# Attention and expert block on 8 cores: another order and arithmetic for the front, value weights in row halves, row groups and query weights split later

## The chip, the cores and the metric

One Trainium2 chip. The program runs on 8 cores, each with its own batch element of the input and all weights; the cores exchange nothing. The time is the device time of the slowest core in microseconds (us). The time before is the median of 3 runs, 299.64 us (299.29 to 299.82).

## What is computed

Per batch element, x has 256 tokens and ctx 1601 rows, both 128 wide. The reference, cut to what matters:

```python
lat = layer_norm(norm(x), ln2_w, ln2_b) * (1 + cond) + cond       # 256 x 128
kv_in = concat(layer_norm(ctx, ln1_w, ln1_b), lat)                 # 1857 x 128
q, (k, v) = lat @ Wq.T, split(kv_in @ Wkv.T)                       # 16 heads of 64
x = x + softmax(q @ k.T / 8) @ v @ Wo.T
y = norm(x)
top 2 of 16 logits y @ router.T; gates = sigmoid(top)
x = x + sum_e w_e * down_e(silu(gate_e(y)) * up_e(y)) + shared(y)  # 16 experts + 2 shared units
```

## The kernel before

**Factoring.** Keys are never formed. With t1, t2, t2k (128 x 128 matrices that fold a layer norm's weight and bias) the query of a head is carried through the key weights: g = t' Wk' q, so a score is a normalised row times g. Likewise the value weights and output weights of each head are multiplied beforehand into m_all, and then with t1 and t2 into m1 (context) and m2 (latents).

**Precision.** A product in f32 is made of fp32r passes: each operand is split into a high part (rounded to fp32r) and a low part (the rest), and `split_product` issues low*high, high*high and high*low. The high part is a copy, on ScalarE mostly; the low part a subtraction, for the big tiles on GpSimd. A plain f32 matmul costs two records of the trace.

**Order of work.** Every engine has an order of its own that is written out by hand, with semaphores between them. In the front, x and ctx are normalised row by row (rows_in; tile 0 and 1 are tokens, 2 to 14 context), turned by TensorE (`turn_rows`) and copied to cols_hi and cols_in; `weigh` forms g of the first pair of heads; 16 products of g with the columns (`maxima`) go through three banks of PSUM, misc, and VectorE reduces each to row maxima (`maximum`); the negated maximum goes into row 0 of g (`shift`). Between the maxima stand the value weight products (`value_weights`).

**Body.** Then come 8 pairs of heads with 15 row tiles each. I count tiles through all pairs, n = 15 p + k. For each tile TensorE computes `scores(n)` three tiles ahead (LEAD) of `values(n)`; ScalarE takes two exponentials of the scores (`exps`: p in f32, p_hi in fp32r), GpSimd subtracts to p_lo, and `values` adds into o_ps. Exponential n waits for the low part of n - 3. `slot_uses(p)` names what goes between the tiles: queries and g of later pairs, the 16 maxima of the next pair, the projection `final` of the pair before. At the tiles in SPLIT_AT, from tile 3 of pair 1 on, ScalarE copies one expert unit from its raw load to its high part (`split_high`), directly behind `exps(n + 3)` of that step, and GpSimd makes its low part behind p_lo of the same number.

**The loads.** SyncE issues x, two halves of ctx, then wv, wo_t, wk_t, wq_t; ScalarE issues small constants and the first pair's wk and wq. The raw expert units use the same SBUF space again: eight late units lie over wo_t, wv and wq_raw, two batches of five units over rows_in. So SyncE waits before it issues them, and one wait stands behind the other:

```python
sp.wait_ge(value_copied, VALUE_PARTS)
sp.wait_ge(wq_split, 1)
sp.dma_start(late_raw ... units READY..)          # 1536 KB
sp.wait_ge(cols_split, COL_CHUNKS); sp.wait_ge(rows_split, len(GROUPS))
sp.dma_start(first_raw ... units 0..4)            # 960 KB, weights_in
```

The query weights of the other seven pairs are split in the front: VectorE copies wq_hi (896 columns), GpSimd subtracts wq_lo and sets wq_split. The rows are split in four GROUPS of 5, 5, 3 and 2 tiles, high parts on ScalarE, low parts on GpSimd (`L478`), all in the front.

## Time and profile before

| | before |
|---|---|
| median of 3 runs | 299.64 us (299.29 to 299.82) |
| the profiled execution, own time | 300.99 us |
| its span, slowest core (core 3) | 299.2 us |
| spans of the cores | 295.7 to 299.2 us |
| DVE, ACT and POOL busy, share of the span | 65%, 65%, 68% |
| first scores(0) on TensorE, core 3 | 34.43 us |

The profile is of one execution; PE is TensorE, DVE VectorE, ACT ScalarE, POOL GpSimd, SP SyncE. All times below count from the start of the span. A row of a timeline has start, duration, engine, line, operation and its operands, a count where several are merged, and in brackets how long the engine had been idle and what released it. The buffer early holds all raw loads, keys_split the split rows and columns, projections the split wq and wk.

### The profile page before, as it was taken

What the parts mean: (1) busy time and instruction counts of PE and PEld (TensorE: products, weight loads), DVE (VectorE), ACT (ScalarE), POOL (GpSimd) and SP (SyncE); (2) the same over time, 40 slices, a digit from 0 to 9 for tenths busy, and PEclk for the clock granted to TensorE, in tenths of its full rate; (3) what the DMA queues carried; (4) which work ended last, traced back from release to release, by engine and by line L of the source; (5) the groups of instructions that cost most, each with busy time, mean ns of one, the idle gap of its engine ahead of it and who ended that gap; (6) DMA issues with size and microseconds to landing.
All of it is one profiled execution on the core that took longest, in us unless ns stands there. A gap on an engine that the chain in (4) does not pass through costs nothing.

```text
span 299.2 us, 4472 instructions; the slowest of 8 cores (295.7 to 299.2 us)
## 1 busy us (share of the span) xinstructions
PE 283.1 (95%) x1467; PEld 231.8 (77%) x1467; DVE 195.9 (65%) x435; ACT 194.2 (65%) x392; POOL 203.6 (68%) x214
## 2 busy tenths in 40 slices
PE   6699899989999998999999999999999999978996
PEld 4476587758888886788888878887888788658995
DVE  3687875784578657875686578668657417347563
ACT  3695696548666855785677568756866797634552
POOL 3388396437787754978777877776888979713553
PEclk9999999999999999999999999999999999999887
DMA  7701710000000000300000000000000000000000
GB/s 167 243 2 43 231 70 2 0 0 0 2 0 0 3 1 0 97 37 0 2 1 0 0 3 0 0 3 0 0 2 0 0 3 0 1 0 0 3 2 18
DMA packets 2405, 7.02 MB, mean 23 GB/s; under 512 B 525, under 2 KB 1230, under 8 KB 2254
## 3 DMA queue, kind: packets, MB, share of 16 engines
q1 hardware_dynamic: 1806, 6.53, 7.4%
q10 hardware_dynamic: 576, 0.20, 0.3%
q8 instruction: 12, 0.20, 0.3%
q14 instruction: 11, 0.09, 0.1%
HBM read 6.60 MB, written 0.13 MB: 22 GB/s over the span
## 4 chain that ended last, share of the span: by engine, by line
PE 82%; DVE 6%; ACT 3%; DMA 3%; issue 3%; POOL 2%; ACTq 0%; DVEq 0%; POOLq 0%
PE score L1047 10%; PE score L1049 10%; PE score L1048 10%; PE o_ps L1047 9%; PE o_ps L1049 9%; PE o_ps L1048 9%; PE misc L1118 7%; DMA early<-in_wq_t 3%; PE misc L1181 2%; PE misc L1180 2%; PE o_ps L1069 2%; DVE part_max L797 1%; PE misc L1078 1%; PE misc L1047 1%; PE misc L1104 1%
## 5 line engine op out<-in xcount | busy, mean ns | idle before, releaser
L495 POOL TENSOR_TENSOR p_lo<-p,p_hi 128x512 fp32r<-128x512 f32 (+1 forms) x116 | 150.6, 1302 | 56.9 <-ACT p_hi L574 47.4
L573 ACT ACTIVATE p<-score 128x512 f32<-128x512 f32 (+1 forms) x120 | 72.3, 602 | 68.3 <-PE score L1049 68.0
L797 DVE TENSOR_REDUCE part_max<-misc 128x1 f32<-128x464 f32 (+1 forms) x128 | 76.4, 636 | 29.6 <-PE misc L1118 27.3
L574 ACT ACTIVATE p_hi<-score 128x512 fp32r<-128x512 f32 (+1 forms) x120 | 71.7, 598 | 0.0
L1047 PE MATMUL o_ps<-p_hi,keys_split 128*128 128x512 f32 (+1 forms) x120 | 49.0, 408 | 0.4 <-POOL p_lo L495 0.3
L1047 PE MATMUL score<-g_hi,keys_split 128*128 128x512 f32 (+1 forms) x120 | 47.8, 398 | 1.1 <-DVE g_hi L808 1.0
L1049 PE MATMUL score<-g_lo,keys_split 128*128 128x512 f32 (+1 forms) x120 | 47.4, 395 | 0.0
L1049 PE MATMUL o_ps<-p_lo,keys_split 128*128 128x512 f32 (+1 forms) x120 | 47.4, 395 | 0.0
L1048 PE MATMUL o_ps<-p_hi,keys_split 128*128 128x512 f32 (+1 forms) x120 | 47.2, 393 | 0.0
L1048 PE MATMUL score<-g_hi,keys_split 128*128 128x512 f32 (+1 forms) x120 | 47.2, 393 | 0.0
L1118 PE MATMUL misc<-keys_split,g_hi 128*128 128x464 f32 x96 | 34.2, 408 | 1.2 <-DVE projections L764 1.0
L1047 PEld LDWEIGHTS score<-g_hi,keys_split 128*128 128x128 f32 (+1 forms) x120 | 22.1, 184 | 7.0 <-issue 1.9
L1049 PEld LDWEIGHTS score<-g_lo,keys_split 128*128 128x128 f32 (+1 forms) x120 | 22.1, 184 | 6.0
L1048 PEld LDWEIGHTS score<-g_hi,keys_split 128*128 128x128 f32 (+1 forms) x120 | 22.2, 185 | 5.8
L1049 PEld LDWEIGHTS o_ps<-p_lo,keys_split 128*128 128x128 f32 (+1 forms) x120 | 22.5, 187 | 5.2
L1047 PEld LDWEIGHTS o_ps<-p_hi,keys_split 128*128 128x128 f32 (+1 forms) x120 | 22.6, 188 | 3.8 <-POOL p_lo L495 1.5
L1048 PEld LDWEIGHTS o_ps<-p_hi,keys_split 128*128 128x128 f32 (+1 forms) x120 | 22.7, 189 | 2.5 <-issue 0.2
L1118 PEld LDWEIGHTS misc<-keys_split,g_hi 128*128 128x128 f32 x96 | 17.7, 188 | 7.7 <-issue 1.7
L517 POOL TENSOR_TENSOR p_lo<-p,p_hi 128x256 fp32r<-128x256 f32 x17 | 12.3, 733 | 9.6 <-ACT p_hi L707 7.8
L764 DVE TENSOR_TENSOR g_lo<-misc,g_hi 128x512 fp32r<-128x512 f32 x16 | 10.3, 687 | 9.8 <-ACT g_hi L535 9.7
L1227 PE MATMUL o_ps<-filler 128*128 128x512 f32 x46 | 13.7, 443 | 1.4 <-DVE filler L855 1.4
L772 DVE CAST q_hi<-misc 64x256 fp32r<-64x256 f32 x28 | 11.8, 422 | 4.2 <-PE misc L1049 3.9
(231 smaller groups left out, 477.0 us busy)
## 6 DMA issues: line engine op xcount, KB each, us to landing
early<-in_units SPq DMA_DIRECT2D x2, 960.0 KB, 5.6
early<-in_units SPq DMA_DIRECT2D x1, 1536.0 KB, 7.5
early<-in_ctx SPq DMA_DIRECT2D x2, 384.0 KB, 5.7
early<-in_wv SPq DMA_DIRECT2D x1, 512.0 KB, 7.3
early<-in_wo_t SPq DMA_DIRECT2D x1, 512.0 KB, 9.3
early<-in_wk_t SPq DMA_DIRECT2D x1, 448.0 KB, 10.0
early<-in_wq_t SPq DMA_DIRECT2D x1, 448.0 KB, 10.5
x_in<-in_x SPq DMA_DIRECT2D x1, 128.0 KB, 2.2
```

What stands on the lines that cost most here:

```text
L495: nc.gpsimd.tensor_tensor(p_lo[0:k, n % RP, :], p32[0:k, n % R32, :], p_hi[0:k, n % RP, :].bitcast(F32), ALU.subtract).then_inc(lows_done, 1)
L517: nc.gpsimd.tensor_tensor(hidden_lo[:, u % RH, :], hidden[:, u % RH, :], hidden_hi[:, u % RH, :].bitcast(F32), ALU.subtract).then_inc(low_ ...
L573: nc.scalar.activation(p32[0:k, n % R32, :], score[0:k, n % SBANKS, :], ACT.Exp)
L574: nc.scalar.activation(p_hi[0:k, n % RP, :], score[0:k, n % SBANKS, :], ACT.Exp).then_inc(exps_done, 1)
L764: ins = nc.vector.tensor_tensor(dst, src, hi.bitcast(F32), ALU.subtract)
L772: ins = nc.vector.tensor_copy(q_hi[rows, SX * h:SX * h + SX], misc[HEAD[h], i, 0:SX])
L797: nc.vector.tensor_reduce(part_max[:, j // 4, j % 4:j % 4 + 1], misc[:, i, 0:width], AX.X, ALU.max).then_inc(emptied[i], 1)
L1047: mm(dst, lo, x_hi, start=start, stop=False)
L1048: mm(dst, hi, x_hi, start=False, stop=False)
L1049: return mm(dst, hi, x_lo, start=False, stop=stop)
L1118: return mm(m[:, 0:MAXW], lhs(0), cols_hi[:, SX + MAXW * c:SX + MAXW * (c + 1)], start=True, stop=True)
L1227: mm(o_ps[:, bank, :], filler[:, 0:P], filler[:], start=True, stop=True)
```

## The change

What it does, by engine:

- **Loads.** The first pair's wk and wq and the constants are one tensor, head, 261 columns, loaded first by ScalarE. wv and wo_t come in halves of four pairs, each with its semaphore.
- **First pair.** Keys, query and g of pair 0 are plain f32 matmuls of first_wk, first_wq and lat_t (`first_weigh`, with the two row halves of the contraction for the two heads); wq, q, wk of pair 0 are not split. Only g is split.
- **Rows.** GpSimd normalises five of the context rows (POOL_ROWS), VectorE one, ScalarE seven as before. Context statistics no longer wait for the latents.
- **Maxima.** Columns are cut at 512, 1024 and 1439, and run column part by column part, so that the first eight need the first two turned groups alone. Late rows are turned ahead of maximum 7. Products of the value weights of the last pairs stand behind maxima 4 and 5, products with t1 in halves behind maxima 8 to 13, the last behind `shift(0)`. Maxima 1 to 4 carry a filler matmul.
- **Fillers.** `keep_busy` 9, 2, 4 and 2 in place of 10, 8, 6 and 7.
- **Pair 0.** ScalarE copies the last t1 product behind the first three exponentials and row groups 2 and 3 at tiles 1 and 2; GpSimd subtracts row groups 1, 2 and 3 behind low parts 2, 5 and 7. The high part of query 2 moves from VectorE to ScalarE.
- **Query weights.** Two of the seven others are split in the front (wq_split 1, 256 columns). The other five, 640 columns, are copied by VectorE at tile 1 of pair 1 and subtracted by GpSimd behind low part 21 (KT + 6), which completes wq_split; SyncE waits for 2.

The core of the diff (removed lines of ScalarE's, VectorE's and TensorE's old order are left out):

```diff
-MAXW = COLS // 4 // 2 * 2
-MAXR = -(-(SC - 3 * MAXW) // 2) * 2
+EARLY_COLS = 1024
+LATE_MAX = -(-(COLS - EARLY_COLS) // 4) * 2
+MAX_COLS = [(0, EARLY_COLS // 2), (EARLY_COLS // 2, EARLY_COLS), (EARLY_COLS, EARLY_COLS + LATE_MAX), (COLS - LATE_MAX, COLS)]
...
-DVE_ROWS = [range(LATS + 3, LATS + FULL // 2), range(LATS + FULL // 2, KT - 4)]
+DVE_ROWS = range(LATS + 3, LATS + 4)
+POOL_ROWS = [range(LATS + 4, LATS + FULL // 2), range(LATS + FULL // 2, KT - 4)]
...
-BUSY = (10, 8, 6, 7)
+BUSY = (9, 2, 4, 2)
+TURN_LATE_AT = 7
+OTHERS_WQ_LOW = KT + 6
+VALUE_PRODUCTS_AFTER = {4: range(0, 2), 5: range(2, 4)}
+VALUE_HALVES = range(8, 14)
+PADDED = range(1, 5)
+EARLY_WQ = 3
+ROWS_LOW = {1: 2, 2: 5, 3: 7}
+ROWS_HIGH = {2: 1, 3: 2}
...
-FIRST = [("lat",), ("wk", 0, 0), ("wk", 1, 0), ("q", 0), ("g", 0, 0), ("g", 0, 1)]
+FIRST = [("wk", 0, 0), ("lat",), ("q", 0), ("wk", 1, 0), ("g", 0, 0), ("g", 0, 1)]
...
-            sp.dma_start(wv[:, :, :], a["wv"]).then_inc(value_in, 16)
-            sp.dma_start(wo_t[:, :, :], a["wo_t"]).then_inc(value_in, 16)
+            for g in range(2):
+                part = slice(PAIRS // 2 * g, PAIRS // 2 * (g + 1))
+                sp.dma_start(wv[:, part, :], a["wv"][:, part, :]).then_inc(value_in[g], 16)
+                sp.dma_start(wo_t[:, part, :], a["wo_t"][:, part, :]).then_inc(value_in[g], 16)
...
             sp.wait_ge(value_copied, VALUE_PARTS)
-            sp.wait_ge(wq_split, 1)
+            sp.wait_ge(wq_split, 2)
             sp.dma_start(late_raw[:, :, :], a["units"][:, READY:UNITS, :]).then_inc(late_in, 16)
...
+                for k in POOL_ROWS[h]:
+                    ins = nc.gpsimd.tensor_scalar(rows_in[:, k, 1:D], rows_in[:, k, 1:D], mean[:, k:k + 1], rstd[:, k:k + 1],
+                                                  ALU.subtract, ALU.mult)
+                ins.then_inc(pool_rows, 1)
+            i, n = TURNS.taken(("lat",))
+            pool.wait_ge(emptied[i], n)
+            nc.gpsimd.tensor_tensor(lat_lo[:], lat_t[:], lat_hi[:].bitcast(F32), ALU.subtract).then_inc(lat_done, 1)
...
-            pool.wait_ge(others_wq_high, 1)
-            nc.gpsimd.tensor_tensor(wq_lo[:, P:], wq_raw[:, P:], wq_hi[:, P:].bitcast(F32), ALU.subtract).then_inc(wq_split, 1)
...
+            pool.wait_ge(others_wq_high, 1)
+            early_wq = slice(P, EARLY_WQ * P)
+            nc.gpsimd.tensor_tensor(wq_lo[:, early_wq], wq_raw[:, early_wq], wq_hi[:, early_wq].bitcast(F32), ALU.subtract).then_inc(wq_split, 1)
+            def rows_low(g):
+                lo, hi = GROUPS[g]
...
+            rows_low(0)
...
+                for g in range(1, len(GROUPS)):
+                    if n == ROWS_LOW[g]:
+                        rows_low(g)
+                if n == OTHERS_WQ_LOW:
+                    pool.wait_ge(others_wq_high, 2)
+                    nc.gpsimd.tensor_tensor(wq_lo[:, EARLY_WQ * P:], wq_raw[:, EARLY_WQ * P:], wq_hi[:, EARLY_WQ * P:].bitcast(F32),
+                                            ALU.subtract).then_inc(wq_split, 1)
...
-            act.dma_start(vec_t[:, :], a["vec_t"]).then_inc(vec_in, 16)
-            act.dma_start(wk_t[:, 0:P], a["wk_t"][:, 0:P]).then_inc(first_wk_in, 16)
-            act.dma_start(wq_raw[:, 0:P], a["wq_t"][:, 0:P]).then_inc(first_wq_in, 16)
+            act.dma_start(head[:, :], a["head"]).then_inc(head_in, 16)
...
+                elif u == ("q", 2):
...
+            first_keys_out(0)
             i, n = TURNS.turn(("lat",))
             act.wait_ge(affine_done, 1)
             act.wait_ge(filled[i], n)
+            for dst, signal in ((lat_t, lat_set), (lat_hi, emptied[i])):
+                nc.scalar.activation(dst[:], misc[:, i, 0:SX], ACT.Identity, scale=q_affine[:, 0:1], bias=q_affine[:, 1:2]).then_inc(signal, 1)
+            take(("q", 0), lambda m: [(first_q, m[:, 0:SX])])
+            first_keys_out(1)
             act.wait_ge(rstd_done, 2)
             normalise(0)
+            first_weighed_high()
+            for j in range(2):
+                cols_high_copy(j)
+            for j in range(2):
+                value_weights_out(j)
+            for j in range(2):
+                cols_copy(j)
             act.wait_ge(rstd_done, 3)
             normalise(1)
+            value_weights_out(2)
+            for j in range(2, COL_CHUNKS):
+                cols_high_copy(j)
+            value_weights_out(3)
+            for j in range(2, COL_CHUNKS):
+                cols_copy(j)
+            value_weights_out(4)
+            act.wait_ge(wq_in, 16)
+            nc.scalar.activation(wq_hi[:, P:EARLY_WQ * P], wq_raw[:, P:EARLY_WQ * P], ACT.Copy).then_inc(others_wq_high, 1)
+            rows_high(0)
+            value_weights_out(5)
+            fold(t2, lat_w[:], lat_b[:], t2_done)
+            value_weights_out(6)
+            rows_high(1)
             for n in range(LEAD):
                 exps(n)
+            value_weights_out(7)
...
+                    for g in (2, 3):
+                        if (p, k) == (0, ROWS_HIGH[g]):
+                            rows_high(g)
...
+                    if p == 1 and k == 1:
+                        dve.wait_ge(wq_in, 16)
+                        nc.vector.tensor_copy(wq_hi[:, EARLY_WQ * P:], wq_raw[:, EARLY_WQ * P:]).then_inc(others_wq_high, 1)
...
+            def value_products(g, quarters):
+                if quarters[0] == 0:
+                    pe.wait_ge(value_in[g], 32)
+                    if g:
+                        pe.wait_ge(value_copied, 2)
+                        pe.wait_ge(cols_copied, 2)
+                for n in quarters:
+                    for o in range(2):
+                        ins = mm(value_bank(2 * g + o)[:, n * P:n * P + P], wv[HEAD[o], 4 * g + n, :], wo_t[HEAD[o], 4 * g + n, :], start=True, stop=True)
+                        if n == 3:
+                            ins.then_inc(value_multiplied, 1)
+            def value_weights(j, half=None):
+                if half != 1:
+                    pe.wait_ge(value_copied, j - 1 if j < 2 * VALUE_PARTS else j)
+                quarters = range(4) if half is None else range(2 * half, 2 * half + 2)
+                t, part = divmod(j - VALUE_PARTS, VALUE_PARTS)
+                ins = mm(value_bank(j)[:, quarters[0] * P:quarters[-1] * P + P], (t1, t2)[t][:],
+                         m_all[:, 4 * part + quarters[0]:4 * part + quarters[-1] + 1, :], start=True, stop=True)
+                if half != 0:
+                    ins.then_inc(value_multiplied, 1)
...
+                if p == 0:
+                    use(("q", 0), lambda m: mm(m[:, 0:SX], first_wq, lat_t[:], start=True, stop=True))
+                    return
...
+            def first_weigh():
+                banks = [TURNS.turn(("g", 0, h)) for h in range(2)]
+                written(("q", 0))
+                for i, n in banks:
+                    pe.wait_ge(emptied[i], n)
+                for s in range(2):
+                    written(("wk", s, 0))
+                    for h, (i, n) in enumerate(banks):
+                        ins = mm(misc[:, i, SX * s:SX * s + SX], first_keys[s][HEAD[h], :], first_q[HEAD[h], :], start=True, stop=True)
+                        if s == 1:
+                            ins.then_inc(filled[i], 1)
...
+            pe.wait_ge(head_in, 16)
             pe.wait_ge(t1_done, 1)
             keys(0, 0)
             keep_busy(BUSY[1])
+            pe.wait_ge(rows_ready, 1)
+            use(("lat",), turned(lambda n: normed2[:, n, :], LATS))
+            keep_busy(BUSY[2])
+            pe.wait_ge(lat_set, 1)
+            queries(0)
+            keep_busy(BUSY[3])
             pe.wait_ge(t2k_done, 1)
             keys(1, 0)
+            first_weigh()
+            value_products(0, range(4))
             pe.wait_ge(token_rows, 1)
             pe.wait_ge(dve_rows, 1)
             pe.wait_ge(act_rows, 1)
             turn_rows(0)
+            pe.wait_ge(pool_rows, 1)
             turn_rows(1)
             for _, _, j in FIRST_MAX:
+                if j == TURN_LATE_AT:
+                    pe.wait_ge(ones_set, 1)
+                    pe.wait_ge(pool_rows, 2)
+                    pe.wait_ge(act_rows, 2)
+                    pe.wait_ge(value_copied, 1)
+                    turn_rows(2)
+                    turn_rows(3)
+                if j % 4 == 0:
+                    pe.wait_ge(cols_high, j // 4 + 1)
+                maxima(0, j, j in PADDED)
+                if j in VALUE_PRODUCTS_AFTER:
+                    value_products(1, VALUE_PRODUCTS_AFTER[j])
+                if j in VALUE_HALVES:
+                    value_weights(VALUE_PARTS + VALUE_HALVES.index(j) // 2, VALUE_HALVES.index(j) % 2)
             shift(0)
+            value_weights(2 * VALUE_PARTS - 1)
```

Where instructions go, as they stand in the engines' queues. GpSimd before, from the end of the front into pair 1; L466 is the split of wq, L472 and L478 those of columns and rows, L495 p_lo, L501 an expert unit's low part:

```order
L466 TENSOR_TENSOR projections<-early,projections 128x896 [waits others_wq_high]
L472 TENSOR_TENSOR keys_split<-early,keys_split 128x512 [waits cols_copied] x3
L472 TENSOR_TENSOR keys_split<-early,keys_split 128x321 [waits cols_copied]
L478 TENSOR_TENSOR keys_split<-early,keys_split 128x640 [waits high_set] x2
L477 TENSOR_TENSOR keys_split<-early,keys_split 65x128 [waits high_set]
...
L495 TENSOR_TENSOR p_lo<-p,p_hi 128x512 [waits values_done,exps_done] x9
L501 TENSOR_TENSOR first_split<-early,first_split 128x384 [waits first_high]
```

GpSimd after; the nine p_lo in one row are those of tiles 13 to 21:

```order
L502 TENSOR_TENSOR keys_split<-early,keys_split 128x640 [waits high_set]
...
L519 TENSOR_TENSOR p_lo<-p,p_hi 128x512 [waits values_done,exps_done] x3
L501 TENSOR_TENSOR keys_split<-early,keys_split 65x128 [waits high_set]
L502 TENSOR_TENSOR keys_split<-early,keys_split 128x256
L519 TENSOR_TENSOR p_lo<-p,p_hi 128x512 [waits values_done,exps_done] x2
...
L519 TENSOR_TENSOR p_lo<-p,p_hi 65x512 [waits values_done,exps_done]
L519 TENSOR_TENSOR p_lo<-p,p_hi 128x512 [waits values_done,exps_done] x9
L526 TENSOR_TENSOR projections<-early,projections 128x640 [waits others_wq_high]
L532 TENSOR_TENSOR first_split<-early,first_split 128x384 [waits first_high]
```

The split of 640 columns of wq has moved from ahead of the columns to behind the low part of tile 21, directly ahead of the first expert unit.

ScalarE after, at tiles 20 to 22 (L606 and L607 are the two exponentials, L616 is `split_high`), and SyncE after:

```order
L606 ACTIVATE p<-score 128x512 [waits values_done,lows_done,scores_done]
L607 ACTIVATE p_hi<-score 128x512
L616 ACTIVATE first_split<-early 128x384 [waits weights_in]
L606 ACTIVATE p<-score 128x512 [waits values_done,lows_done,scores_done]
L607 ACTIVATE p_hi<-score 128x512
```

```order
L407 DMA early<-in_wq_t 128x896
L408 DMA router_t<-in_router_t 128x16
L412 DMA early<-in_units 128x3072 [waits wq_split,value_copied]
L418 DMA early<-in_units 128x1920 [waits rows_split,cols_split]
L418 DMA early<-in_units 128x1920 [waits units_split]
```

On these two engines nothing of this has moved: ScalarE's first copy of a unit stands behind the exponentials of tile 21, and SyncE issues the late units ahead of the first batch, before as after; what has changed is the number that SyncE waits for.

## Rows read from the trace of the kernel before

**Rows 1.** page of the profile: busy time of each engine and its share of the span.

```profile
PE 283.1 (95%) x1467; PEld 231.8 (77%) x1467; DVE 195.9 (65%) x435; ACT 194.2 (65%) x392; POOL 203.6 (68%) x214
```

**Rows 2.** busy time by stretch, core 3.

```profile
core 3: us, PE busy (x) PEld busy (x) DVE busy (x) ACT busy (x) POOL busy (x), PEclk, DMA share, GB/s
...
34.40:68.90 34.50, 32.69 (x149) 24.44 (x150) 25.53 (x49) 21.70 (x42) 20.42 (x21) 1.00 0.09 29
68.90:255.00 186.10, 184.88 (x941) 154.08 (x940) 124.11 (x235) 131.02 (x250) 143.25 (x116) 1.00 0.02 6
```

**Rows 3.** chain of waits that ended last, first 60 us (start, us, what).

```profile
1.65 8.15 DMA early<-in_wq_t
```

**Rows 4.** timeline of VectorE, first 66 us (start, us, line, operation).

```profile
6.89 1.26 DVE L746 BATCH_NORM_STATS2 stats<-early 128x6 f32<-128x128 f32 x6 [1.49 <-DMA early<-in_ctx]
...
29.04 3.76 DVE L797 TENSOR_REDUCE part_max<-misc 128x1 f32<-128x464 f32 x6 [0.43 <-PE misc L1118]
...
59.53 1.72 DVE L772 CAST q_hi<-misc 64x256 fp32r<-64x256 f32 x4
```

**Rows 5.** timeline of GpSimd, first 46 us.

```profile
10.51 0.20 POOL L447 TENSOR_TENSOR shrunk<-shrunk,rstd 128x6 f32<-128x6 f32 x1
...
15.83 0.63 POOL L454 TENSOR_SCALAR t<-ident,lat_w 128x128 f32<-128x128 f32 x1
...
25.84 1.54 POOL L478 TENSOR_TENSOR keys_split<-early,keys_split 128x640 fp32r<-128x640 f32 x1
...
36.59 7.57 POOL L495 TENSOR_TENSOR p_lo<-p,p_hi 128x512 fp32r<-128x512 f32 x6 [1.86 <-ACT p_hi L574]
```

**Rows 6.** timeline of ScalarE, first 46 us.

```profile
13.16 1.26 ACT L614 ACTIVATE early<-early,shrunk,rstd 128x127 f32<-128x127 f32 x3
...
18.67 1.09 ACT L535 ACTIVATE g_hi<-misc 128x512 fp32r<-128x512 f32 x2
...
33.19 0.41 ACT L657 ACTIVATE keys_split<-early 128x256 fp32r<-128x256 f32 x1
...
45.19 0.60 ACT L573 ACTIVATE p<-score 128x512 f32<-128x512 f32 x1 [0.32 <-PE score L1049]
```

**Rows 7.** timeline of TensorE, first 42 us.

```profile
14.84 1.06 PE L1085 MATMUL score<-ident,early 128*128 128x128 f32 x8 [0.55 <-DVE early L756]
...
20.71 1.16 PE L1066 MATMUL o_ps<-early 64*128 64x128 f32 x8
...
34.43 0.47 PE L1047 MATMUL score<-g_hi,keys_split 128*128 128x512 f32 x1 [0.97 <-DVE g_hi L808]
```

**Rows 8.** DMA issues: operation, queue, count, KB each, median us from issue to landing.

```profile
early<-in_units SPq DMA_DIRECT2D x2, 960.0 KB, 5.6
early<-in_units SPq DMA_DIRECT2D x1, 1536.0 KB, 7.5
...
early<-in_wv SPq DMA_DIRECT2D x1, 512.0 KB, 7.3
...
x_in<-in_x SPq DMA_DIRECT2D x1, 128.0 KB, 2.2
```

**Rows 9.** timeline of SyncE's DMA queue, whole span.

```profile
2.65 0.35 SPq L388 DMA_DIRECT2D early<-in_wv  x1
...
27.64 0.33 SPq L396 DMA_DIRECT2D early<-in_units  x1
```

**Rows 10.** timeline of ScalarE, 76 to 92 us.

```profile
79.17 0.52 ACT L583 ACTIVATE first_split<-early 128x384 fp32r<-128x384 f32 x1
```

**Rows 11.** timeline of GpSimd, 76 to 92 us.

```profile
79.36 1.29 POOL L495 TENSOR_TENSOR p_lo<-p,p_hi 128x512 fp32r<-128x512 f32 x1 [0.52 <-ACT p_hi L574]
```

**Rows 12.** timeline of TensorE, 77 to 96 us.

```profile
85.96 0.40 PE L1047 MATMUL score<-g_hi,keys_split 128*128 128x512 f32 x1
```

**Rows 13.** core 1, three stretches around its idle TensorE (columns as in rows 2).

```profile
9.00:12.00 3.00, 0.00 (x0) 0.00 (x0) 0.73 (x3) 1.92 (x6) 1.07 (x3) 0.96 0.90 275
12.20:15.10 2.90, 2.86 (x9) 2.56 (x10) 2.80 (x21) 2.38 (x8) 0.89 (x1) 0.50 0.34 127
```

235 lines of the change are left out of this document (99 added, 136 removed).

## Prediction

> **What bounds the kernel now.** I read the busy shares first, then the stretches, then the chain of waits, then the timelines around each place that the change touches. TensorE is busy for 95% of the span [rows 1]. From the first scores at 34.43 [rows 7] to 68.90 it idles 1.8 us, and in the 186 us after that 1.2 us [rows 2]. So whatever the front saves ends up in the total, and whatever stops TensorE later is paid in full, since no slack absorbs it.
>
> The front, 34.43 us long, is a different matter: there the chain runs over the arrival of the first query weights (issued 1.65, in at 9.80, [rows 3]), over ScalarE and VectorE preparing and splitting latents and keys, and then over 16 row maxima.
>
> **The front, step by step (core 3).** The new order takes the small weights in one load with the first constants, multiplies the first pair in plain f32 without splitting, and so takes the 9.80 arrival off the chain. What is late next is the context:
> - Statistics of the first half start at 6.89 as now [rows 4]: x and the new joint load of 134 KB go ahead of it, in place of x and two small loads of 130 KB beside it. The inverse roots are done at 10.7 [rows 5]. ScalarE then normalises three rows, 1.26 us, and copies the two products g_hi, 1.09 us [rows 6]: 13.1.
> - Beside it the first value products need the first halves of two weights. As many bytes go ahead of them as ahead of the end of wv now, which is issued at 2.65 [rows 9] and lands 7.3 us later [rows 8], 10.0; I take 10.2. Four products are eight records and 1.16 us, the last record's end included [rows 7]; the eight take 2.2: 12.4. The two groups of turned rows take 1.06 us [rows 7], 13.4, and the copy of their columns waits on ScalarE for g_hi: 13.7. The first maxima bank is full at 14.0, and VectorE, which has then written g_lo, begins at 14.1.
> - Sixteen maxima at 0.627 us each (six in 3.76 us, [rows 4]) are 10.0 us; the new column cuts, 512 and 418 wide, add up to the same columns. Between the fifth and the eighth I count 1.6 us of stalls: the second value products and the turned late rows stand in TensorE's queue there, and ScalarE has two weight copies, two column copies and four rows ahead of them. GpSimd's part of the late rows, a power and three rows at 0.63 us [rows 5], ends by 16 and is hidden. So the last maximum ends at 25.7. The last weight product lies between shift and scores where VectorE is busy anyway.
> - From the last maximum to the first scores is 1.6 us now (29.04 + 3.76 to 34.43, [rows 4, 7]). With 0.3 us for the late product: first scores at 27.6. **Saved: 6.8 us.** The ends: 8 us if the context comes a microsecond earlier, 5 us if the value products run at TensorE's half clock (their 2.2 us become 4.4).
>
> **The start of pair 0.** Work that stood in the front is now in ScalarE's queue among the exponentials: one weight copy (0.6 us pitched at 0.5) and three copies of row groups (0.3, 0.2 and 0.3 us of pitch by the 0.41 us of a 256 wide one, [rows 6]), 1.3 us. I count 0.6 us that ScalarE had to spare up to 45.19, half of it the 0.32 us of that row. The next keys' low parts, and with them the products g of pair 1, come **0.7 us** late. GpSimd gets three row groups, 1.5 us for the 640 wide one, between low parts at 1.26 us each [rows 5]; by my count the low part for the fourth values is ready 0.3 us before it is wanted, so this costs nothing, or up to 1 us if I am off by a step. Moving the third query's high part from VectorE (1.72 us, [rows 4]) to ScalarE, idle there, takes about **0.4 us** out of the wait for the second shift.
>
> **The late split of the query weights.** This is the large term. SyncE issues the load of the late experts when wq_split is complete, and the load of the first batch of experts behind it. Now the first of the two is issued at 27.64 [rows 9], and their 7.5 and 5.6 us [rows 8] are over long before ScalarE copies unit 0 at 79.17, directly behind the exponential of tile 21 (tiles counted from 0 over all pairs, [rows 10]). After the change the second wq_split comes from GpSimd behind the low part of that same tile 21. So ScalarE stands in its queue waiting for a load that is issued only after GpSimd has followed ScalarE's last exponential. What follows, in the times of the trace of before:
> - the low part of tile 21 starts at 79.36, behind its exponential, and ends at 80.6 [rows 11]; the 640 wide split takes 1.54 us, by the row group of that width [rows 5]: 82.2. SyncE then waits for nothing else, and issues the late load at once and the batch 0.4 us later.
> - Landing of the batch after 82.2. The late load alone took 7.5 us, a batch alone 5.6 [rows 8]. Low end: both run side by side, 0.4 + 5.6 = 6.0. High end: one after the other with everything paid twice, 13.1. Both go through SyncE's queue, but not all of a batch's 5.6 us is transfer: a load of 128 KB takes 2.2 us [rows 8], most of which a queued load can overlap. So I take 7.5 + 5.6 - 2.2 = 10.9: 93.1.
> - ScalarE copies unit 0, 0.5 us [rows 10], and does exponential 22, 1.1 us: 94.7. TensorE runs on until the scores of tile 25, which need it and started at 85.96 [rows 12]. It is stopped for 8.7 us.
> - What comes with it: exponentials 22 to 24 and their low parts were three tiles ahead and are now none ahead, about 0.6 us of waits at 1.29 us per low part [rows 11]. After a shorter idle stretch core 1 shows TensorE's clock falling to half, 1.2 GHz, for the 2.9 us that follow [rows 13]; half of that less what the waits hide is 0.5 us. **Lost: 9.8 us**, between 4.9 (low end) and 12.
>
> A rule that weighs on this: the Trainium skill, page "DMA: Bandwidth & Descriptors", section "Queues, rings and completion order", says that one engine's descriptors of a ring are taken in ring order. By it the batch waits for the whole late load and the loss is near 9.8; were the loads side by side it would be 4.9. No run here has the two loads queued together.
>
> **Sum.** -6.8 + 0.7 - 0.4 + 9.8 = +3.3 us. The profiled execution took 300.99 us with a span of 299.2, so it would be 304.3 there; the median of the runs shown is 1.35 us lower, 299.64, and 302.9 follows.
>
> **Rivals.**
> - **The two loads share the queue** (faster). The batch lands 6.0 us after 82.2, the stop is 3.8 us and the loss 4.9: 298.0. The point from which the sign turns is a landing 7.6 us after the first issue. For it: the load rates in the rows are those of one load each, and nothing shows them together. Against: both are on SyncE's queue, and 1536 KB go ahead of 960. Chance 0.10.
> - **No stop at all** (faster). If the copy of unit 0 did not have to wait for the load, only the front and pair 0 count (-6.5): 293.1. The order of the rows in the queues speaks against it, and I find no other issue of that load. Chance 0.07.
> - **The front gives less** (slower). The value products fall into a half clock stretch on the slow cores, since the new order has 17 filler matmuls ahead of the maxima in place of 31; core 1 shows such a fall already [rows 13]. The front saves 5 us or less and the stop stays: 304.7 to 306. Chance 0.13.
> - **Forecast**: front and stop as above, 0.70. Its own range is 300.5 to 305. The last stage holds no changed instruction.
>
> **How the numbers follow.** What a measurement of this kernel can tell from no change is 0.2%, 0.6 us. Faster by more than that (under 299.04): the first two rivals, 0.17, and 0.01 of the forecast's tail: 0.18. Within it: 0.06, where both ends of the stop meet. Slower: 0.76. The range 297.5 to 306 takes in the rival at 298.0 and the weak front, and leaves out the case without a stop and the tails.
>
> **What would show it.** Right: first scores near 27.6; the unit loads issued near 75.5 (82.2 less the 6.7 gained); ScalarE idle for 13 us ahead of its first copy to first_split, released by the DMA; TensorE idle for some 9 us ahead of the scores of tile 25 and at half clock behind it; the later pairs shifted by a constant. Wrong: a copy of unit 0 that waits less than 8 us, first scores later than 29.5 or earlier than 26, or a pair 0 that loses over 2 us.

## The result, and the profile of the changed kernel

**321.74 us** (four executions, 321.43 to 322.24) against 299.47 (299.25 to 299.82) of the kernel before: a ratio of 1.0743, interval 1.0720 to 1.0766. The sign was forecast, the size was not: 302.9 with a range up to 306.

The steps first. On core 3, the core of the rows ahead of the prediction, and on core 0, TensorE's timeline answers to [rows 7] and [rows 12] (start, duration, and in brackets the idle time before):

```profile
core 3 of [0, 1, 2, 3, 4, 5, 6, 7], span 317.5 us
...
26.56 0.47 PE L1102 MATMUL score<-g_hi,keys_split 128*128 128x512 f32 x1
...
85.66 0.80 PE L1102 MATMUL score<-g_hi,keys_split 128*128 128x512 f32 x1 [7.54 <-ACT p_hi L607]
```

```profile
core 0 of [0, 1, 2, 3, 4, 5, 6, 7], span 319.6 us
...
27.68 0.47 PE L1102 MATMUL score<-g_hi,keys_split 128*128 128x512 f32 x1
...
87.79 0.79 PE L1102 MATMUL score<-g_hi,keys_split 128*128 128x512 f32 x1 [8.59 <-ACT p_hi L607]
```

The first scores come 7.9 us earlier than the 34.43 of [rows 7] on core 3. The stop is there, 7.54 us on core 3 and 8.59 on core 0 (6.8 to 8.7 over the eight cores), ahead of the scores of tile 25. Its cause, on core 0: GpSimd's late split, SyncE's two loads, their landings (the last two rows, us from issue to landing), and ScalarE's copy of unit 0, where [rows 10] had no wait at all:

```profile
72.50 1.29 POOL L519 TENSOR_TENSOR p_lo<-p,p_hi 128x512 fp32r<-128x512 f32 x1 [0.57 <-ACT p_hi L607]
73.74 1.55 POOL L526 TENSOR_TENSOR projections<-early,projections 128x640 fp32r<-128x640 f32 x1
```

```profile
75.39 0.33 SPq L412 DMA_DIRECT2D early<-in_units  x1
75.81 0.39 SPq L418 DMA_DIRECT2D early<-in_units  x1
```

```profile
86.25 0.52 ACT L616 ACTIVATE first_split<-early 128x384 fp32r<-128x384 f32 x1 [13.82 <-DMA early<-in_units]
```

```profile
early<-in_units SPq DMA_DIRECT2D x1, 1536.0 KB, 8.6
early<-in_units SPq DMA_DIRECT2D x1, 960.0 KB, 10.4
```

What the prediction does not have stands in the stretches behind the stop. Core 3, TensorE alone (the columns are busy time, matmul records, granted clock, DMA share, GB/s):

```profile
core 3: us, PE busy (x), PEclk, DMA share, GB/s
27.00:75.00 48.00, 46.27 (x226) 1.00 0.00 1
75.00:87.00 12.00, 4.46 (x18) 0.84 0.63 213
87.00:94.00 7.00, 7.00 (x31) 0.78 0.00 0
94.00:130.00 36.00, 35.27 (x166) 0.81 0.03 6
130.00:190.00 60.00, 60.00 (x270) 0.81 0.04 14
190.00:250.00 60.00, 60.00 (x271) 0.81 0.00 1
250.00:280.00 30.00, 29.62 (x135) 0.97 0.00 1
280.00:319.00 39.00, 32.16 (x236) 1.00 0.02 4
```

From 94 us to about 255 the granted clock is 0.81 of full, on all eight cores; in [rows 2] it is 1.00 up to 255. The stretch from 250 to 280 us holds both: the clock is back at 1.00 from about 256 us on, with TensorE as busy as before (29.62 of 30 us). One line of the page of the changed kernel shows it (core 0, tenths of full by fortieths of the span):

```profile
PEclk9999999999668888888888888888888899999999
```

The same line of the page of the kernel before (core 3) shows that level too, but only at its end:

```profile
PEclk9999999999999999999999999999999999999887
```

What that costs is read best from ScalarE, whose rows hold all 120 exponentials. The first exponential of pair 3 and that of pair 4, core 3, changed kernel:

```profile
132.04 0.60 ACT L606 ACTIVATE p<-score 128x512 f32<-128x512 f32 x1 [0.49 <-PE score L1104]
163.44 0.60 ACT L606 ACTIVATE p<-score 128x512 f32<-128x512 f32 x1 [0.49 <-PE score L1104]
```

The same two of the kernel before:

```profile
126.56 0.60 ACT L573 ACTIVATE p<-score 128x512 f32<-128x512 f32 x1 [0.31 <-PE score L1049]
154.26 0.60 ACT L573 ACTIVATE p<-score 128x512 f32<-128x512 f32 x1 [0.31 <-PE score L1049]
```

A pair takes 31.40 us at 0.81 and 27.70 at 1.00: 11.8% less work in a microsecond. (TensorE's matmul records say 10.8%, 541 in the 120 us from 130 to 250 against 941 in the 186.1 us of [rows 2], but a trace can lack some of them.) By the starts of the exponentials, core 3 loses and gains as follows, beside what the prediction had for the same stage:

| core 3, us | before | changed | changed less before | of it in this stage | forecast |
|---|---|---|---|---|---|
| exponential 0 | 35.43 | 27.52 | -7.9 | -7.9 | -6.8 |
| exponential 21 | 78.19 | 70.24 | -8.0 | 0.0 | +0.3 |
| exponential 30 | 95.34 | 97.33 | +2.0 | +9.9 | +9.8 |
| exponential 105 | 236.96 | 257.08 | +20.1 | +18.1 | 0 |
| exponential 119, the last | 258.93 | 279.06 | +20.1 | 0.0 | 0 |
| end of the span | 299.2 | 317.5 | +18.3 | -1.8 | 0 |

The 18.1 us are the stage at 0.81. The 1.8 us of the last stage come back because it ran at 1.00 here, and at 0.82 on core 3 from 276 to 298 us before. Core 0, the slowest, ended another 2.1 us later: its first scores came 1.1 us later than core 3's and its stop was 1.1 us longer. So the missing 19 us are nearly all a clock, not a wait. Cores of the same occasion that kept their clock show it too: in the changed kernel's second execution cores 2 and 3 had a mean clock of 0.98 to 0.99 and ended at 299.0 and 301.8 us, the other six, at 0.89, at 316.8 to 320.1; in the third, cores 0, 1, 6 and 7 had 0.98 to 0.99 and ended at 297.9 to 300.8.

The same two kernels were therefore set beside each other on four more occasions (the first runs of experiments 1, 2, 4 and 5 were made on the chip of the third occasion, without the changed kernel beside them):

| occasion | before, us | changed, us | changed less before |
|---|---|---|---|
| first | 299.47 | 321.74 | +22.3 |
| second | 301.43 | 304.27 | +2.8, ratio 1.0105 (1.0071 to 1.0140) |
| third, cores 0 to 3 only | 298.4 | 303.4 | +5.0 |
| fourth | 304.87 | 307.48 | +2.6 |
| fifth | 306.19 | 309.22 | +3.0 |

Where a table or a text below says "cores 0 to 3 only", cores 4 to 7 had a mean clock near 0.9 in every kernel, the kernel before too, so the number is the span of the slowest of cores 0 to 3, its median over the executions, and lacks the 1.8 us that lie around a span and are in every expected time; on the fourth and fifth occasion cores 0 to 3 had the lower clock (0.94 to 0.98, against 0.96 to 1.00 of cores 4 to 7), in all kernels alike, so no ratio is drawn there. By the spans of cores 4 to 7 alone, the fourth occasion gives +3.2 us.

On the second occasion, core 3, the same stretches of the same kernel:

```profile
core 3: us, PE busy (x), PEclk, DMA share, GB/s
...
87.00:94.00 7.00, 7.00 (x33) 0.87 0.00 0
94.00:130.00 36.00, 35.27 (x174) 0.92 0.08 28
130.00:190.00 60.00, 60.00 (x310) 1.00 0.00 1
190.00:250.00 60.00, 60.00 (x302) 1.00 0.00 1
```

The clock falls to 0.81 here too, but for some 15 us between 100 and 120, and is back at 1.00 on this core for the other pairs, with 612 records in the same 120 us. The stop is that of the first occasion (core 0):

```profile
85.41 0.52 ACT L616 ACTIVATE first_split<-early 128x384 fp32r<-128x384 f32 x1 [13.78 <-DMA early<-in_units]
```

```profile
86.96 0.79 PE L1102 MATMUL score<-g_hi,keys_split 128*128 128x512 f32 x1 [8.54 <-ACT p_hi L607]
```

### The profile page after: what moved, and what is told of

It is laid out like the page before. It is cut to its first block and busy times, and to the rows that moved or that the text cites. A ratio compares the mean times of both kernels' runs of the same rounds, so it can differ in the third digit from the quotient of the medians.

```text
span 319.6 us, 4452 instructions; the slowest of 8 cores (316.0 to 319.6 us)
## 1 busy us (share of the span) xinstructions
PE 299.2 (94%) x1462; PEld 249.8 (78%) x1462; DVE 191.4 (60%) x419; ACT 192.4 (60%) x388; POOL 207.8 (65%) x222
## 5 line engine op out<-in xcount | busy, mean ns | idle before, releaser
L606 ACT ACTIVATE p<-score 128x512 f32<-128x512 f32 (+1 forms) x120 | 72.1, 601 | 80.6 <-PE score L1104 80.0
L858 DVE TENSOR_REDUCE part_max<-misc 128x1 f32<-128x418 f32 (+1 forms) x128 | 76.7, 638 | 48.2 <-PE misc L1201 34.9
L607 ACT ACTIVATE p_hi<-score 128x512 fp32r<-128x512 f32 (+1 forms) x120 | 71.6, 597 | 0.0
L1102 PE MATMUL score<-g_hi,keys_split 128*128 128x512 f32 (+1 forms) x120 | 51.2, 426 | 8.8 <-ACT p_hi L607 8.6
L1102 PE MATMUL o_ps<-p_hi,keys_split 128*128 128x512 f32 (+1 forms) x120 | 52.1, 434 | 0.4 <-POOL p_lo L519 0.3
L1104 PE MATMUL score<-g_lo,keys_split 128*128 128x512 f32 (+1 forms) x120 | 50.7, 422 | 0.0
L1103 PE MATMUL score<-g_hi,keys_split 128*128 128x512 f32 (+1 forms) x120 | 50.7, 422 | 0.0
L1103 PE MATMUL o_ps<-p_hi,keys_split 128*128 128x512 f32 (+1 forms) x120 | 50.4, 420 | 0.0
L1104 PE MATMUL o_ps<-p_lo,keys_split 128*128 128x512 f32 (+1 forms) x120 | 50.4, 420 | 0.0
L1102 PEld LDWEIGHTS score<-g_hi,keys_split 128*128 128x128 f32 (+1 forms) x120 | 24.6, 205 | 15.8 <-ACT p_hi L607 9.0
L1201 PE MATMUL misc<-keys_split,g_hi 128*128 128x418 f32 (+1 forms) x96 | 35.0, 430 | 0.9 <-DVE projections L818 0.7
L1103 PEld LDWEIGHTS score<-g_hi,keys_split 128*128 128x128 f32 (+1 forms) x120 | 24.6, 205 | 5.7
L1102 PEld LDWEIGHTS o_ps<-p_hi,keys_split 128*128 128x128 f32 (+1 forms) x120 | 25.1, 210 | 3.7 <-POOL p_lo L519 1.5
L1103 PEld LDWEIGHTS o_ps<-p_hi,keys_split 128*128 128x128 f32 (+1 forms) x120 | 25.1, 209 | 2.7 <-issue 0.2
L1201 PEld LDWEIGHTS misc<-keys_split,g_hi 128*128 128x128 f32 x96 | 20.3, 212 | 6.0 <-DVE projections L818 1.2
L532 POOL TENSOR_TENSOR first_split<-early,first_split 128x384 fp32r<-128x384 f32 x10 | 10.0, 1004 | 11.5 <-ACT first_split L616 11.5
```

What stands on the lines that cost most here:

```text
L532: nc.gpsimd.tensor_tensor(w_lo(u), w_raw(u), w_hi(u).bitcast(F32), ALU.subtract).then_inc(units_split, 1)
L606: nc.scalar.activation(p32[0:k, n % R32, :], score[0:k, n % SBANKS, :], ACT.Exp)
L607: nc.scalar.activation(p_hi[0:k, n % RP, :], score[0:k, n % SBANKS, :], ACT.Exp).then_inc(exps_done, 1)
L858: nc.vector.tensor_reduce(part_max[:, part, c:c + 1], misc[:, i, 0:width], AX.X, ALU.max).then_inc(emptied[i], 1)
L1102: mm(dst, lo, x_hi, start=start, stop=False)
L1103: mm(dst, hi, x_hi, start=False, stop=False)
```

## The experiments

The theory at the start: the late split stops TensorE on all cores, and the stop and the common start behind it bring the 0.81. The rival: the new front brings it, with or without a stop.

**1. The late load second.** The changed kernel, SyncE's two loads in the other order.

```diff
-            sp.wait_ge(value_copied, VALUE_PARTS)
-            sp.wait_ge(wq_split, 2)
-            sp.dma_start(late_raw[:, :, :], a["units"][:, READY:UNITS, :]).then_inc(late_in, 16)
             ...
             for u in range(0, READY, BATCH):
                 if u:
+                    sp.wait_ge(value_copied, VALUE_PARTS)
+                    sp.wait_ge(wq_split, 2)
+                    sp.dma_start(late_raw[:, :, :], a["units"][:, READY:UNITS, :]).then_inc(late_in, 16)
                     sp.wait_ge(units_split, u)
```

> Edit: the changed kernel, with one thing moved: SyncE issues the first batch of units before the load of the late units, so that ScalarE's first copy of a unit no longer waits behind the late split of the query weights. In the changed kernel's profile ScalarE idles 13.82 us for that load, TensorE then 8.59 us before the scores of tile 25, and from 95 to 250 us its granted clock is 0.81, where it was 1.00 before. Theory A (the stop is the cause of both, of the idle time and of the clock of 0.81 behind it): no idle time of over 1 us on TensorE between 70 and 95 us, granted clock 1.00 up to the experts' stage, and about 293 us (291.5 to 294.5), the 299.5 of the kernel before less the 6 to 7 that the first scores come earlier. Theory B (the clock of 0.81 comes from the new front, and would come without the stop): no stop, but a clock of 0.81 over some 150 us, and about 310 us (306 to 314).

Cores 0 to 3 only: 292.9 us, 5.3 under the 298.2 of the kernel before; with the 1.8 us, 294.7, at the upper edge of theory A's 294.5. No stop; but the clock did fall to 0.81 for 10 to 20 us from 72 us on, which the theory had not said. The whole chip needed the second occasion:

> Edit: as in the first run of this kernel, SyncE issues the first batch of units before the load of the late units. There cores 0 to 3 ended at 291.1 to 293.4 us, with no stop and a clock of 0.81 over 10 to 20 us from 72 us. Theory A: no stop, and on an undisturbed chip about 293 us (291.5 to 296). Theory B (the new front brings the long 0.81): 310 us or more, on all cores.

295.07 us against 301.43, ratio 0.9789 (0.9749 to 0.9830). The batch is issued at 41.85 on core 3, long before it is wanted, and ScalarE copies unit 0 without a wait:

```profile
41.85 0.33 SPq L418 DMA_DIRECT2D early<-in_units  x1
73.94 0.33 SPq L416 DMA_DIRECT2D early<-in_units  x1
```

```profile
70.38 0.59 ACT L607 ACTIVATE p_hi<-score 128x512 fp32r<-128x512 f32 x1
70.86 0.53 ACT L616 ACTIVATE first_split<-early 128x384 fp32r<-128x384 f32 x1
```

```profile
27.00:75.00 48.00, 46.22 (x225) 0.99 0.07 21
75.00:95.00 20.00, 20.00 (x93) 0.88 0.23 79
95.00:130.00 35.00, 33.78 (x176) 1.00 0.09 29
130.00:250.00 120.00, 120.00 (x604) 1.00 0.00 1
```

(The stretches are core 0's.) TensorE is busy in all of 75 to 95, where the changed kernel stops. So the stop costs 304.27 less 295.07, 9.2 us, and a fall to 0.81 can come without any stop. Theory B's 310 us did not come either; but as the changed kernel beside it had no long fall on this occasion, that does not clear the new front of the long fall of the first.

**2. The late split alone**, on the kernel before with its old front. Not shown: VectorE's copy in the front is cut to the same 256 columns, and TensorE waits for the late part ahead of the queries of pair 3.

```diff
-            nc.gpsimd.tensor_tensor(wq_lo[:, P:], ...).then_inc(wq_split, 1)
+            nc.gpsimd.tensor_tensor(wq_lo[:, early_wq], ...).then_inc(wq_split, 1)
             ...
+                if n == OTHERS_WQ_LOW:
+                    pool.wait_ge(others_wq_high, 2)
+                    nc.gpsimd.tensor_tensor(wq_lo[:, EARLY_WQ * P:], ...).then_inc(wq_split, 1)
             ...
-            sp.wait_ge(wq_split, 1)
+            sp.wait_ge(wq_split, 2)
             ...
+                    if p == 1 and k == 1:
+                        nc.vector.tensor_copy(wq_hi[:, EARLY_WQ * P:], wq_raw[:, EARLY_WQ * P:]).then_inc(others_wq_high, 1)
```

> Edit: the kernel before, with the late split of the query weights alone (256 columns early, the rest copied by VectorE in pair 1 and its low part by GpSimd six tiles into the pair, with SyncE's load of the late units behind it); the front is the old one. Theory A (stop, then a clock of 0.81 behind it): a stop of 7 to 9 us near 88 to 94 us, a granted clock of 0.81 from near 100 us for some 150 us, and about 328 us (322 to 332), that is the changed kernel's 321.7 and the 6 to 7 of the old front. Theory B (the clock belongs to the new front): the stop alone, a clock of 1.00 behind it, and about 309 us (307 to 312).

Cores 0 to 3 only: 309.9 us, 11.7 over the kernel before, in the median of six executions. In one of the six, cores 0 to 3 had a mean clock of 0.90 to 0.92, against 0.96 to 0.99 in the others, and ended at 316.5 to 323.1 us; in another, cores 4 to 7 had 0.81 to 0.82 in place of their 0.89 and ended at 334.7 to 338.6. So a long fall can come with the old front, which theory B rules out. On the second occasion:

> Edit: as in the first run of this kernel, the kernel before with the late split of the query weights alone. There cores 0 to 3 ended at 303 to 311 us in five of six executions, with a stop of TensorE near 85 to 95 us. Theory A: on an undisturbed chip 0.81 behind the stop on most cores, and 322 to 332 us. Theory B (0.81 belongs to the new front): about 309 us, clock 1.00.

311.63 us, ratio 1.0342 (1.0304 to 1.0381), +10.2 us, and neither 0.81 over 150 us nor theory A's 322 to 332 us; B's +9.5 is near. The clock was not 1.00 behind the stop, as B has it: 0.81 from about 109 to 124 us on core 0, a short fall, and another from about 78 to 90, ahead of the stop. As the changed kernel had only a short one there too, this run does not part the two theories on the long fall. The stop, with the old front (core 0):

```profile
93.51 0.79 PE L1056 MATMUL score<-g_hi,keys_split 128*128 128x512 f32 x1 [7.13 <-ACT p_hi L581]
```

The parts now nearly add up: -6.4 for the front (experiment 1), +10.2 for the late split, +3.8 together, +2.8 measured.

**3. The changed kernel again**, beside the runs of experiments 1, 2 and 4.

> Edit: none, the changed kernel again, beside the two that follow on the same chip. In the four runs before this one the cores of one die ran at mean clocks of 0.89 to 0.91 in every kernel, the kernel before among them, so that only cores 0 to 3 tell the kernels apart there (spans of 291 to 293 us for the late load second, 303 to 311 for the late split alone, 297 to 302 with the stop filled, 295 to 299 for the kernel before). Theory A (the stop brings the 0.81, by the pair of cores and not by the kernel's every run): cores that stay at 1.00 end at 298 to 302 us, as cores 2, 3 and cores 0, 1, 6, 7 did in two of the changed kernel's first runs; cores that fall to 0.81 end at 316 to 320; about 321.7 us where the chip is undisturbed. Theory B (the 0.81 of the first runs was that chip's and not the kernel's): about 302 us.

304.27 us, as in the table; theory B's 302 is nearer than A's 321.7. Three more occasions were taken, to find a chip that holds the fall:

> Edit: none, the changed kernel beside the three that follow, on another occasion. On its first occasion it took 321.7 us (from 95 to 255 us six to eight of its cores at 0.81), on the second 304.3 us (0.81 for 10 to 20 us only, at 105 and 135), against 299.5 and 301.4 of the kernel before. Theory A (how long a fall of the clock to 0.81 lasts is a matter of the chip and occasion, the stop only sets it off): one of the two again, 303 to 306 or 318 to 323 us, with the same issue times of the loads (near 75.5) and the same idle time of TensorE (7 to 9 us) in either. Theory B (the first occasion was no property of the kernel at all): 303 to 306 us, as the kernel before at 0.98 to 1.00.

> Edit: none, the changed kernel beside the two that follow. So far 321.7 us on its first occasion (0.81 from 95 to 255 us on six to eight cores), 304.3 on the second, and on the third, where the kernel before itself had one die at 0.9, its cores 0 to 3 ended at 303.4 in the median run. Theory A (the stop sets off a fall whose length belongs to the chip and occasion): 303 to 306, or 318 to 323 us where a fall lasts, seen then in the experts' stage of the kernel before as well (at 0.81 up to its end). Theory B (the first occasion was none of the kernel's doing): 303 to 306 us.

> Edit: none, the changed kernel, on one more occasion, in search of the lasting fall. Theory A (set off by the stop, its length that of the chip and occasion): 0.5 to 1 per cent above the kernel before, or 318 to 323 us where a fall lasts. Theory B (the first occasion was none of the kernel's doing): 0.5 to 1 per cent above the kernel before.

None of the three gave it again. The times are in the table.

**4. TensorE busy in the stop.** The changed kernel with 36 matmuls ahead of the scores of tile 25, which nothing reads; first with constants, then with the operands of score products.

```diff
+                    if (p, k) == (1, 7):
+                        i, turn = TURNS.turn(("max", 2, 12))
+                        pe.wait_ge(emptied[i], turn)
+                        for _ in range(FILL):
+                            mm(misc[:, i, :], filler[:, 0:P], filler[:], start=True, stop=True)
```

> Edit: the changed kernel, with 36 matmuls of TensorE's filler (constant operands) ahead of the scores of tile 25, in the place where TensorE stands idle for 8.59 us; they compute nothing that is used. The loads and ScalarE's wait are untouched. Theory A1 (what brings the 0.81 is that TensorE goes idle and starts again): the stop stays, about 8 us long, TensorE's clock is 1.00 in and behind it, and about 301 us (299 to 304). Theory A2 (the 0.81 comes when real products start again on all cores at once, whatever TensorE did in the meantime): 0.81 over some 150 us as in the changed kernel, and about 320 us (317 to 323).

> Edit: as in the first run of this kernel, 36 matmuls of constant operands in the place of TensorE's idle time. There cores 0 to 3 ended at 297.3 to 299.6 us with a clock of 1.00 in every window of 5 us from 0 to 290. Theory A1 (TensorE's idle time and its start again bring the long 0.81): about 301 us on an undisturbed chip, clock 1.00. Theory A2 (the start of real products on all cores does): about 320 us, 0.81 from 95 us on.

> Edit: as the run that filled the stop with 36 matmuls, but with the operands of real score products (context columns by the query's high part) in place of constants; they compute nothing that is used. With constants it took 303.3 us on the second occasion, 1.0 less than the changed kernel, and its clock was 1.00 behind the stop on cores 0 to 3. Theory A1 (it is the idle time and the start again that bring the fall behind the stop): the same 303 us and a clock of 1.00 from 85 to 130 us on most cores. Theory A3 (constant operands spared the supply, which real ones do not): falls to 0.81 at 85 to 110 us again, and 304 to 306 us.

Constants: 300.9 us on cores 0 to 3 at first (kernel before 298.2), and on the second occasion 303.30 us, ratio 1.0060 (1.0036 to 1.0085), 1.0 us under the changed kernel beside it. ScalarE waits as long as before; only TensorE's idle time is gone, and with it half clock and fall (core 0):

```profile
85.81 0.52 ACT L617 ACTIVATE first_split<-early 128x384 fp32r<-128x384 f32 x1 [13.81 <-DMA early<-in_units]
```

```profile
75.00:95.00 20.00, 19.41 (x88) 1.00 0.37 128
95.00:130.00 35.00, 33.80 (x175) 1.00 0.09 29
```

So of the stop's 9.2 us about 1 is the clock behind TensorE's idle time, in the time of the slowest core. That is a lower end: the slowest cores of the filled kernel were among cores 4 to 7, which had short falls all the same (0.82 from 105 to 110 us on core 5). On cores 0 to 3 the filling gave back 2.5 us (302.3 to 299.75). Core 0 of the two profiles splits it: from exponential 22 to 30 12.02 us against 11.26, the half clock, and from 30 to 45 32.46 against 31.22, the short fall: 0.8 and 1.2 us. The other 7 to 8 are the wait itself. Theory A2's 320 us were not tested, as the changed kernel beside it had no long fall either.

Real products did the same on cores 0 to 3 in four of six executions (mean clock 0.99 to 1.00, 300.1 us in the median). In the other two cores 0 to 3 ran at a mean clock of 0.87 and 0.86 and ended at 322.7 and 323.7 us, which neither theory had: a long fall by its mean (only the profiled execution, one of the four, has a trace), and 36 matmuls filled the place where TensorE would have been idle.

**5. A shorter stop.** The changed kernel, the late split three tiles earlier.

```diff
-OTHERS_WQ_LOW = KT + 6
+OTHERS_WQ_LOW = KT + 3
...
-                    if p == 1 and k == 1:
+                    if p == 1 and k == 0:
```

> Edit: the changed kernel, with the late split of the query weights three tiles earlier (GpSimd's low part at tile 19 of the order in place of 22, VectorE's copy one tile earlier), so that the loads are issued some 5 us earlier. Expected of the stop: 2 to 4 us in place of 8.59. Theory C (any stop of over about a microsecond on all cores brings the clock of 0.81): about 315 us (312 to 318), the 321.7 less the 5 to 6 us of the stop. Theory D (a short stop does not): a clock of 1.00 and about 295.5 us (294 to 298), that is 293 and the stop of 2 to 4.

> Edit: the late split of the query weights three tiles earlier, as in the run of that name. There TensorE's idle time was 3.17 us on core 0 in place of 8.59, and cores 0 to 3 ended at 292 to 297 us. Theory (the stop costs its own length and the half clock behind it, and no more): half the way between the late load second and the changed kernel, 298 us (296.5 to 299.5). Rival (a short stop costs as much, as the clock falls to half behind it all the same): 301 us or more.

Cores 0 to 3 only: 296.4 us and 298.0, against 298.2 and 298.4 of the kernel before and, in the second case, 303.4 of the changed kernel. With the 1.8 us the first is 298.2, far from theory C's 312 to 318 and just over D's 294 to 298, and D's clock of 1.00 was not there: core 3 had 0.81 for 10 us from 100 on. The second is 5.4 us under the changed kernel, as much as the stop is shorter (2.95 us on core 0 against 8.37). In one of its six executions cores 4 to 7 had a mean of 0.84 to 0.85 in place of their 0.90 and ended at 318.2 to 320.3 us. The third run was on the fourth occasion:

> Edit: the late split of the query weights three tiles earlier. Its stop was 3.17 us on core 0, and cores 0 to 3 ended some 5.5 us earlier than those of the changed kernel in the median run. Theory (the stop costs its own length and the half clock behind it): 298 to 300 us where the kernel before is at 299 to 302. Rival (a short stop costs as much as a long one): 302 us or more.

301.42 us, 6.1 under the changed kernel's 307.48 (4.35 by the spans of cores 4 to 7). There the stop was 2.7 us (changed kernel 8.0), the wait of ScalarE 9.0, on core 0:

```profile
80.39 0.53 ACT L616 ACTIVATE first_split<-early 128x384 fp32r<-128x384 f32 x1 [9.04 <-DMA early<-in_units]
```

```profile
81.94 0.80 PE L1102 MATMUL score<-g_hi,keys_split 128*128 128x512 f32 x1 [2.68 <-ACT p_hi L607]
```

The price follows the length of the stop; that a short stop costs as much as a long one is refuted.

**6. The late load second, on the other occasions.**

> Edit: SyncE issues the first batch of units before the load of the late units, as before. On the second occasion 295.1 us, 0.979 of the kernel before. Expected again: no stop, 294 to 296 us where the kernel before takes 299 to 302, on any chip; if the chip is one on which a fall of the clock lasts, Theory A says that this kernel, without a stop, has none before the experts' stage (293 to 296 us), and the rival that its own full start near 70 us sets one off (310 us or more).

> Edit: SyncE issues the first batch of units before the load of the late units. 295.1 us on the second occasion, 0.979 of the kernel before. Where the kernel before is at 299 to 302 us: 294 to 296 us. Should the changed kernel beside it be at 318 to 323 us, Theory A says 293 to 296 us for this one, which has no stop; the rival, that its own full start near 70 us (where its clock fell to 0.81 for 10 to 20 us on most cores) sets off a lasting fall as well, 310 us or more.

> Edit: SyncE issues the first batch of units before the load of the late units. Two to two and a half per cent below the kernel before. Should the changed kernel beside it be at 318 to 323 us: Theory A says 293 to 296 us for this one, its rival (the full start near 70 us sets off a lasting fall as well) 310 us or more.

Third occasion, cores 0 to 3 only: 292.6 us, before 298.4, changed 303.4. Fourth: 297.13 us, before 304.87. Fifth: 300.83 us, before 306.19; one of its six executions there took 313.47, cores 0 to 3 at a mean of 0.88 to 0.89 against 0.95 to 0.96 in the other five: by its mean, a long fall in a kernel without a stop. It is the best version of those tried, 5.4 to 7.7 us under the kernel before on whole chips and 5.3 to 5.8 on cores 0 to 3.

## What held in the prediction, and the step that failed

- **"Saved: 6.8 us"**: within its ends of 5 and 8. First scores at 26.56 on core 3, forecast 27.6 (7.9 saved), and at 27.68 on core 0, where they stood at 32.88 before (5.2 saved). With the start of pair 0 (+0.7) and the third query (-0.4) the forecast was -6.5; up to exponential 21 core 3 shows -8.0, so that the two small terms, +0.3 together, came to 0.0; they were not tested apart. That experiment 1 as a whole measured -6.4 is partly luck: short falls of the clock are in it, which the -6.5 does not have.
- **The loads "issued near 75.5"**: 75.39 and 75.81 on core 0. The landing was taken as 10.9 us behind the first issue, "7.5 + 5.6 - 2.2": the batch landed 10.8 us behind it on core 0 (0.42 + 10.4) and 9.8 on core 3. Alone, in experiment 1, it took 5.9. So the rival "the two loads share the queue", with a landing after 6.0 us, is out. The rule of the Trainium skill that the prediction cites, page "DMA: Bandwidth & Descriptors", section "Queues, rings and completion order", is that one SDMA engine takes the descriptors of a ring in their order. These rows agree: on core 0 the batch, the smaller of the two loads, landed 2.2 us behind the other.
- **"ScalarE idle for 13 us", "TensorE idle for some 9 us"**: 13.82 and 8.59 on core 0, 12.77 and 7.54 on core 3.
- **"Lost: 9.8 us"**: +9.9 on core 3 by the table above, up to exponential 30; 9.2 us with the new front (changed kernel less late load second, second occasion), 10.2 with the old one.
- **"No stop at all ... 293.1"**: as a forecast of the changed kernel it was wrong, as the price of such a kernel it was near: 0.9789 of 299.47 is 293.2.
- **The step that failed** is the last of the large term, "What comes with it": half a clock over 2.9 us, "0.5 us", as the whole price of the clock; and with it "the later pairs shifted by a constant". In the changed kernel's profile the later pairs ran at 0.81 for 161 us and lost 18.1 us on core 3. The half clock itself was undersized too: it lasted some 4.5 us behind the stop on cores 0 and 3, not 2.9, and on the second occasion half clock and short fall together cost 1.0 us of the slowest core's time and 2.5 on cores 0 to 3. The range had no case for a fall to 0.81, although the kernel before showed it from 276 us to its end on six of its cores; I read the granted clock only around the stop and up to 255 us.

On the second occasion the changed kernel is at 1.0105 of the kernel before, which on the first would be 302.6; the forecast was 302.9. That does not make the forecast right. The time measured for it is 321.74, in four executions of four, and what made it so stands nowhere in the sum.

**What stays open.** What sets off the long fall. That it needs a stop of TensorE is refuted, as far as the mean clock of an execution tells: three executions without one had such a mean on cores 0 to 3 (two of the filled stop with real products, one of the late load second). That it needs the new front is refuted in the same way, by the late split alone. That it belongs to the chip alone is not shown either: beside the changed kernel's four of four on the first occasion, the kernel before had none in its four there, and in its 41 later ones cores 0 to 3 never had a mean under 0.93, nor cores 4 to 7 under 0.97 where they were free of the steady 0.9. But the variants had a long fall in only 6 of their 76 executions (two of the late split alone, one of the split three tiles earlier, two of the filled stop with real products, one of the late load second), and the changed kernel in none of its 21 later ones, which is too few to tell them from the kernel before. The first occasion's chip may be one that holds a fall once it has come: the kernel before held its own fall there from 276 us to the end. No kernel without a stop ran on it, so this is argued and not shown.

The Trainium skill, page "TensorE: Matmul & The Clock Gate", section "Seeing it yourself", tells of a peak-current limiter that takes a whole die to 13/16 of its clock once three of its cores run dense matmuls, and holds it there while the load lasts. The level agrees with the 0.81 here. Against the rest stand eight cores at 1.00 under the same load from 27 to 75 us on the first occasion, the return to 1.00 with TensorE still busy, after 161 us there and after some 15 us on the second, and falls by pairs of cores.

## What to carry to other kernels

When a change makes a load wait for work that has moved, look for who stands behind that load on every engine in order, and put the load that is wanted first ahead in the queue: the two loads in the other order were worth 9 us here, and turned a loss into a gain. A load queued behind another lands later by most of the other's time (10.8 us after the first issue here, where each alone takes 7.5 and 5.6), so its own duration is no guide. And read the granted clock to the end of the trace of before: a level of 0.81 that holds anywhere is a case that a range has to price, by the time that one pair of heads takes at either level, and one occasion does not tell its odds.

## What the runs showed of the hardware

- The granted clock falls by pairs of cores. In the first run of the late load second cores 0 and 1 fell near 73 us and cores 2 and 3 near 80 us. In the changed kernel's profile of the first occasion all eight cores fell to 0.81 between 93.5 and 95.5 us and were back at 1.00 at 256, the two cores of a pair within some 0.3 us of each other, with TensorE busy before and behind.
- At 0.81 a pair of heads takes 31.40 us in place of 27.70, 11.8% less work in a microsecond, not 19% less.
- The changed kernel, at the same place, fell for 161 us on one occasion and for some 15 us on another, with idle times that hardly differ (13.82 and 13.78 us of ScalarE, 8.59 and 8.54 of TensorE, core 0) and loads issued at 75.39 and 74.61.
- A matmul stream kept up through ScalarE's wait, with constants or with real operands, kept the clock of cores 0 to 3 at 1.00 behind it in most executions (core 0 with constants: 1.00 from 75 to 130 us, where the changed kernel beside it had 0.76 to 0.92). On cores 4 to 7 it did not: core 5 had 0.82 from 105 to 110 us.
- A load of 960 KB issued 0.4 us behind one of 1536 KB on the same queue landed 10.4 us after its issue on core 0; issued alone it took 5.9.
